# An index operation between the gathers of the first block, and four looked-up features in each later block

**Profile.** How to read it: one execution, slowest core, us unless ns; L and a number is a source line. 1 busy time by engine, 2 the same in 40 slices (tenths; PEclk the granted TensorE clock), 3 DMA queues, 4 the chain that set the end, 5 groups by cost and what they waited for, 6 DMA issues and landing times.

```text
span 404.0 us, 7422 instructions
## 1 busy us (share of the span) xinstructions
PE 374.3 (93%) x2864; PEld 315.2 (78%) x2864; DVE 271.2 (67%) x465; ACT 247.5 (61%) x400; POOL 240.7 (60%) x231
## 2 busy tenths in 40 slices
PE   0399888999999989999999999999999999999996
PEld 0387666887889867888889888888889888788894
DVE  4859997867665665958566666966665667564762
ACT  3366556737765786546765787556675787545542
POOL 6777778687777775687777772777777720000000
PEclk9889999999999999999999999999999999999999
DMA  7945678499866667597776657697776656686502
GB/s 234 297 136 161 199 202 228 140 268 307 266 175 199 184 181 228 167 288 223 245 228 200 211 182 220 204 303 229 219 227 199 181 179 196 221 284 181 176 17 101
DMA packets 33618, 83.68 MB, mean 207 GB/s; under 512 B 6640, under 2 KB 12976, under 8 KB 33072
## 3 DMA queue, kind: packets, MB, share of 16 engines
q1 hardware_dynamic: 26416, 75.86, 58.8%
q0 software_dynamic: 7168, 7.35, 9.0%
HBM read 74.90 MB, written 8.29 MB: 206 GB/s over the span
## 4 chain that ended last, share of the span: by engine, by line
PE 77%; DVE 7%; DMA 5%; POOL 3%; ACT 3%; issue 3%; SPq 1%; DVEq 0%
PE h1p L683 16%; PE h1p L685 15%; PE h1p L684 15%; PE misc L752 4%; PE misc L676 4%; PE misc L678 4%; PE misc L677 4%; PE misc L685 3%; PE misc L683 3%; PE misc L684 3%; POOL emb L428 3%; PE misc L720 2%; DMA emb<-tables_dram,idx 2%; PE misc L708 2%; DVE wsplit L566 2%
## 5 line engine op out<-in xcount | busy, mean ns | idle before, releaser
L428 POOL DMA_INDIRECT emb<-tables_dram,idx x224 | 239.9, 1071 | 84.4 <-issue 65.8
L566 DVE TENSOR_TENSOR wsplit<-wraw,wsplit 128x512 fp32r<-128x512 f32 (+1 forms) x224 | 144.4, 687 | 68.3 <-ACT wsplit L446 67.3
L446 ACT CAST wsplit<-wraw 128x1024 fp32r<-128x1024 f32 (+1 forms) x112 | 117.2, 1049 | 39.1 <-PE h1p L685 23.2
L683 PE MATMUL h1p<-wsplit,xhi 128*128 128x512 f32 x256 | 105.3, 411 | 0.0
L685 PE MATMUL h1p<-wsplit,xhi 128*128 128x512 f32 x256 | 102.0, 398 | 0.4 <-issue 0.4
L684 PE MATMUL h1p<-wsplit,xlo 128*128 128x512 f32 x256 | 101.7, 397 | 0.0
L458 ACT COPY z<-misc 64x256 f32<-64x256 f32 (+1 forms) x120 | 46.5, 387 | 19.9 <-DVE xlo L572 18.8
L685 PEld LDWEIGHTS h1p<-wsplit,xhi 128*128 128x128 f32 x256 | 48.6, 190 | 11.7
L683 PEld LDWEIGHTS h1p<-wsplit,xhi 128*128 128x128 f32 x256 | 48.7, 190 | 11.0 <-issue 0.6
L684 PEld LDWEIGHTS h1p<-wsplit,xlo 128*128 128x128 f32 x256 | 48.9, 191 | 9.9
L676 PE MATMUL misc<-h1hi,wsplit 128*128 128x256 f32 x128 | 36.4, 284 | 0.7 <-issue 0.7
(11 more groups left out here) (48 smaller groups left out, 454.6 us busy)
## 6 DMA issues: line engine op xcount, KB each, us to landing
wraw<-w_dram SPq DMA_DIRECT2D x96, 512.0 KB
wraw<-w_dram SPq DMA_DIRECT2D x16, 500.0 KB
wraw<-tables_dram SPq DMA_DIRECT2D x8, 512.0 KB
gram_scratch<-dg SPq DMA_DIRECT2D x4, 1024.0 KB, 5.1
out_dram<-res SPq DMA_DIRECT2D x16, 250.0 KB, 2.4
emb<-tables_dram,idx POOLq DMA_INDIRECT x224, 3.8
xb<-xt_dram SPq DMA_DIRECT2D x8, 256.0 KB, 4.9
gc<-gram_scratch SPq DMA_DIRECT2D x16, 64.0 KB, 3.4
```

Of the source, the lines that this page charges most:

```text
L428: nc.gpsimd.indirect_dma_start(emb[:, n % 2, k, t, f * D:(f + 1) * D], None, tables, bass.IndirectOffsetOnAxis(ap=idx[:, BT * n + t, 2 * k ...
L446: nc.scalar.copy(whi(u % RING, w), wraw[:, u % RAWS, 0:w]).then_inc(s_whi, 1)
L566: last = nc.vector.tensor_tensor(wlo(u % RING)[:, part], wraw[:, u % RAWS, part], whi(u % RING)[:, part].bitcast(fp32), ALU.subtract)
L683: nc.tensor.matmul(dst, hi, whi(slot)[:, cols], start=start, stop=False, skip_group_check=True)
```

**Old kernel.**

| what | before |
|---|---|
| time, median of 3 | 407.5 us |
| time of the profiled execution | 405.77 us |
| its span in the profile | 404.0 us |
| TensorE matmul busy | 374.3 us (93%), 2864 instructions |
| VectorE busy | 271.2 us (67%), 465 |
| ScalarE busy | 247.5 us (61%), 400 |
| GpSimd busy | 240.7 us (60%), 231 |
| gathers, busy on GpSimd | 239.9 us, 224 of them |
| share of the chain that ended last | TensorE 77%, VectorE 7%, DMA 5%, GpSimd 3% |

**Reference program.**

```python
F = 32; V = 1000; D = 64; B = 1024
H1, H2, OUT = (1024, 512, 1000)
e = emb_tables[jnp.arange(F)[None, :], x]           # (1024, 32, 64)
gram = jnp.einsum('bid,bjd->bij', e, e)
iu, ju = jnp.triu_indices(F, k=1)
cross = gram[:, iu, ju]                             # (1024, 496)
h = jnp.concatenate([e.reshape(B, F * D), cross], axis=1)
h = jax.nn.relu(h @ W1 + b1)                        # 2544 -> 1024
h = jax.nn.relu(h @ W2 + b2)                        # 1024 -> 512
logits = h @ W3 + b3                                # 512 -> 1000
return jax.nn.sigmoid(logits)
```

**Modification.** In the first block GpSimd writes an index pattern of 256 columns into a scratch tile before each gather of a first feature (but the very first gather), and waits for it: 21 such operations among 44 gathers. In each later block tile 14 is looked up as well as tile 15, so 14 tiles are gathered there in place of 15, and 53 tiles in place of 56 in all. The order of the items in the later blocks moves with it.

```diff
-GT = 15
-LOOKED_UP = ((11, 12, 13, 14, 15),) + ((15,),) * (BLOCKS - 1)
+GT = 14
+LOOKED_UP = ((11, 12, 13, 14, 15),) + ((14, 15),) * (BLOCKS - 1)
...
     def later_block(n):
-        yield from emb(n, 15)
+        yield from emb(n, 14)
...
         yield ("th", n - 1, 3)
+        yield ("ones", n, 1, 0, VC)
         yield from l2(n - 1, 0)
         yield ("tr", n, 2)
         yield from emb(n, 2)
         yield from l2(n - 1, 1)
+        yield ("look", n, 15)
         yield from emb(n, 3)
         yield from l2(n - 1, 2)
         yield ("tr", n, 3)
         yield from emb(n, 4)
         yield from l2(n - 1, 3)
         yield ("tr", n, 4)
-        yield from emb(n, 5)
+        yield from emb(n, 15)
         yield from l3(n - 1, 0)
         yield ("tr", n, 5)
-        yield from emb(n, 6)
+        yield from emb(n, 5)
+        yield from l3(n - 1, 1)
         yield ("tr", n, 6)
-        yield from l3(n - 1, 1)
-        yield ("tr", n, 7)
-        yield from emb(n, 7, 8)
+        yield from emb(n, 6, 7)
...
         yield ("pairs", n)
         if more:
-            yield ("look", n + 1, 15)
+            yield ("look", n + 1, 14)
...
-    done = (("gram", 0), ("emb", 0, 9), ("pair", 0, 1), ("emb", 1, 15), ("emb", 1, 1), ("l2", 0, 1), ("l2", 0, 2)) if n == 1 else \
-        (("gram", n - 1), ("emb", n - 1, 11), ("emb", n - 1, 14), ("pair", n - 1, 3), ("emb", n, 1), ("l2", n - 1, 1),
-         ("l2", n - 1, 2))
+    done = (("gram", 0), ("emb", 0, 9), ("pair", 0, 1), ("emb", 1, 14), ("l2", 0, 0), ("look", 1, 15)) if n == 1 else \
+        (("gram", n - 1), ("emb", n - 1, 11), ("pair", n - 1, 0), ("emb", n, 14), ("l2", n - 1, 0), ("look", n, 15))
...
+        gap = sb("gap", [P, 256], i32)
...
+            gaps = 0
             for g, (n, k, t, f) in enumerate(gathers):
...
+                if n == 0 and g > 0 and f == 0:
+                    gaps += 1
+                    nc.gpsimd.iota(gap[:], [[1, 256]], base=0, channel_multiplier=0).then_inc(s_gap, 1)
+                    pool.wait_ge(s_gap, gaps)
```

More of the change, by code:

```diff
@@ L102, in products @@
         yield ("gram", n)
-        yield from emb(n, 5 if n == 0 else 9)
+        yield from emb(n, 5 if n == 0 else 8)
         yield ("rest", n)
-        yield from emb(n, 6 if n == 0 else 10)
+        yield from emb(n, 6 if n == 0 else 9)
         if more:
             yield ("ones", n + 1, 0, 0, VC)
-        yield from emb(n, 7 if n == 0 else 11)
+        yield from emb(n, 7 if n == 0 else 10)
         yield ("move", n)
-        yield from emb(n, 8 if n == 0 else 12)
+        yield from emb(n, 8 if n == 0 else 11)
         yield from l3(n - 1, 2)
-        yield from emb(n, *((9, 10) if n == 0 else (13,)))
+        yield from emb(n, *((9, 10) if n == 0 else (12,)))
         yield ("pairs", n)
         if more:
-            yield ("look", n + 1, 15)
+            yield ("look", n + 1, 14)
         if n > 0:
-            yield from emb(n, 14)
+            yield from emb(n, 13)
         if more:
@@ L244, in recsys_kernel @@
         s_hot = sem("s_hot")
-        s_emb = [[sem(f"s_emb{i}_{m}") for m in range((GT + 1) // 2)] for i in range(2)]
+        s_gap = sem("s_gap")
+        s_emb = [[sem(f"s_emb{i}_{m}") for m in range(GT // 2)] for i in range(2)]
         s_raw = [sem(f"s_raw{r}") for r in range(RAWS)]
```

**Estimate beforehand.** TensorE was taken to set the pace over most of the span, GpSimd's gathers in the first block. 407.5 + 8 + 5 - 1.5 is 419 us, set to 417 for partial hiding; 8 chances in 10 for 408 to 422 us.

**After the run.** Run time went up by 2.0%.

The changed kernel takes 416.37 us (median of 10 runs, 414.55 to 417.91) against 407.74 us for the kernel before (10 runs, 406.48 to 409.48). The ratio is 1.0204, 95% interval 1.0178 to 1.0231: it is 8.6 us slower. The two profiled executions lie further apart than that, 404.0 and 416.3 us of span (405.77 and 418.3 us of time): the one of before was 2 us under its median, the one of after 2 us over. Neither is among the ten.

The account below looks back on a forecast made before the run.

Parts of the forecast that it names:

- index operations that delay the gathers of the first block: First block, GpSimd: 21 operations of 0.35 to 0.6 us each put the last gather 5 to 12 us later, likeliest 8.
- one more look-up in each later block: TensorE, three later blocks: 16 matmuls come in, two transposes fall away; 1.6 us more per block, 5 us in all.
- a wait that falls away: Second block: TensorE's 1.52 us wait for the last gathered tile is given back; later blocks show no such wait.
- VectorE had room for the comparisons: Later blocks: VectorE, 67% busy, has room for eight more comparisons per block; a local wait of some tenths is possible.
- The step that failed: First block: nothing there can take up the last gather's delay of 5 to 12 us, 8 us in the likeliest case.
- The 2 us that were taken off: First block, GpSimd: part of the index operation may hide in the 0.30 us between gathers, so 417 us, not 419.
- The way to the other side: Start: pauses shorten the first transposes' 6.1 us wait and later gathers; about 404 us. Faster by over 0.5%: 0.13.

**Why the prediction was right.**

The forecast was 417 us, slower for two reasons: index operations that delay the gathers of the first block, 8 us, and one more look-up in each later block, 5 us, of which a wait that falls away gives 1.5 back. That made 419 us, and 2 us were taken off because a part of the index operations may hide. The measured time is 416.37 us and both reasons hold, but the larger of the two terms was set too high, and what was taken off for it was about right in size and not in its reason.

**The main cause of the loss is that the index operations delay the gathers that pace the first block.** With the 21 operations added to the kernel before and nothing else changed it takes 412.55 us against 407.38 us, 5.2 us of the 8.6. GpSimd issues the first block's 44 gathers one behind the other with 0.30 us between them, and an operation of 256 columns takes 0.35 to 0.49 us. On averages of three traces each (the kernel before twice and the one with the look-ups alone; the changed kernel, the one with the index operation alone and the changed one with extra matmuls in two waits), the last gather of the first block is issued at 62.7 us without the operations and at 70.9 us with them, 8.2 us later, and the first pairwise products begin 6.2 us later. The length of the operation sets the loss: with the look-ups there, 0, 8 and 256 columns took 411.05, 413.06 and 416.37 us; without them, 0, 256 and 512 columns took 407.4, 412.55 and 418.78 us. TensorE's waits for gathers are a poorer sign: 16.0 and 17.0 us in two kernels with the operations, but 8.9 and 14.4 us in two executions of the kernel before.

**The second cause is the additional look-up, 3.7 us by itself** (411.05 us against 407.38 without the index operations; interval 2.9 to 5.3 us, from the ratios 1.0072 and 1.0130). The third and the fourth block's stretches grow by 1.5 and 1.7 us. This is what TensorE's rows give: sixteen matmuls, 1.9 us together, come in, and two transposes of at most 0.3 go out, so little is left for the new order of the items to explain, which no run changes alone. The forecast had 1.6 us for a block and 5 in all. The stretch up to the second block's products grows by 0.15 us alone, as forecast, because the wait of 1.52 us for that block's last gathered tile is gone. The forecast's net, 5 less 1.5, is 3.5 us. VectorE had room for the comparisons: no new wait for it shows in the later blocks.

**The two parts add up**: 5.2 + 3.7 = 8.9 us, measured 8.6.

**What was mis-sized: the index operation, 8 us forecast and 5.2 measured.** By its own runs alone that is not beyond doubt (four runs, interval 3.7 to 8.5 us). But the whole change costs at most 9.4 us and the look-ups without the index operations at least 2.9, which leaves 6.5 us at most; from that kernel to the changed one it is 5.3 us.

The step that failed was that nothing in the first block could take up the later gathers. The delay on GpSimd was as forecast, 8.2 us, but the products moved by 6.2 only, so 2.1 us were taken up behind the last gather's issue. Of these, 1.5 us lie between that issue and the last transposes: 3.2 to 4.9 us in the three traces without the operations, 2.4 to 2.9 with them. The last gather landed sooner, 2.4 us after its issue with the index operation alone against 3.1 and 4.2 us in two traces without it. The other 0.5 us lie between those transposes and the products, where one of the traces without the operations had a lower clock behind its wait of 2.35 us. The long wait moved ahead to the transposes before the last ones (4.7 us with the index operation alone, 4.2 in the changed kernel), and the last ones had nothing left to wait for there. Why the last gather lands sooner is not shown. With 512 columns it took 3.3 us, a wait of 2.99 us stood ahead of the last transposes again, and the time rose by 6.2 us where 4.4 had been reckoned one for one; four runs on each side do not settle that difference.

**The 2 us that were taken off were partly luck.** They stood for index operations that hide in the 0.30 us between two gathers. There only some 0.03 us of each hid, 0.6 us in all. That the total came within 1 us of the measured time is due to what was taken up elsewhere.

**The single trace misled in the other direction.** By the two profiled executions alone the first block lost 9.6 us. A second trace of the same kernel before had its products at 71.9 us and not 68.9; the first was an execution of 2 us under the median. On averages of three traces the first block lost 6.2 us, near the 5.2 of the timed runs.

**TensorE's clock is not the reason for the changed kernel's loss.** Behind its waits of 3.24 and 4.23 us for gathers in the first block, TensorE's matmuls of 512 columns started every 0.43 us in place of every 0.23, for about 5 and 4 us. The granted clock was 0.50 from 46.0 to 50.5 us and from 70.5 to 74.4 us, the lower of its two levels (1.2 GHz). That is about 4.3 us of longer matmuls. Windows of the changed kernel (length, TensorE, weight load, VectorE, ScalarE and GpSimd busy, granted clock, DMA share, GB/s):

```profile
20.00:41.00 21.00, 18.48 (x87) 15.44 (x88) 15.39 (x30) 11.31 (x22) 17.17 (x20) 1.00 0.41 118
41.00:57.00 16.00, 11.37 (x47) 8.94 (x45) 13.18 (x28) 7.12 (x12) 13.07 (x16) 0.79 0.71 216
57.00:79.00 22.00, 17.40 (x110) 14.03 (x114) 14.88 (x28) 11.95 (x23) 17.54 (x21) 0.84 0.53 153
```

With extra matmuls in those two waits the matmuls behind them ran at full speed, and the kernel took 416.79 us, no less than without them. From the fifth to the last transposes TensorE won 1.9 us, and then waited for the last gather again. A lower clock behind the last of the waits is another matter, since no further gather hides it: with 512 columns, and with the look-ups alone, it put about 1 us between the last transposes and the products. The Trainium skill, page "TensorE: Matmul & The Clock Gate", section "Wait — 56ns, not 53.3ns?", gives 426.7 ns from start to start at 512 columns at the lower level and 215.7 ns at the upper one; the trace agrees at the lower (0.43 us) and shows a little more at the upper (0.23 us), and the measurement decides.

**The way to the other side did not come about.** Pauses were to let gathers and weight loads get out of each other's way and shorten the first wait of 6.1 us. It was 6.8 us in the changed kernel, and 4.3 and 3.7 us in two others with the same pauses, against 6.1, 6.4 and 5.5 us in three traces without them. So it may have been shorter in some executions, but the block was later all the same. The gathers did not get shorter: the first 44 were busy 46.4 us before and 49.0 us after (46.0 to 48.4 us in the other traces).

What stays open is how a pause changes the time that a gather takes to land. It was 3.5 us for the 40th gather in the changed kernel and 4.8 with operations of 8 columns, and for the last one 2.4 to 4.2 us; no run isolates it.

**What to carry to other kernels.**

An engine that is only 60% busy can still pace a stage: GpSimd's gathers stood one behind the other in the first block with 0.30 us between them, and 8.0 us of operations put between them delayed the last gather by 8.2 us and the kernel by 5.2 us. Before gathers are traded for matmuls, look at whose wait ends last in each stage: in the two last blocks TensorE never waited for a gather, so each look-up cost its full 1.5 to 1.7 us there. Take two traces of a kernel before you size a term of a few us from one stage of it.

**What the runs showed of the hardware.**

The first block with the same work, in two executions of the kernel before and one of the kernel with the look-ups alone, began its products at 68.85, 71.92 and 71.15 us. In the second its first 44 gathers were busy 1.9 us longer than in the first (one took 2.48 us in place of 1.19), and the last one was issued 1.7 us later. In the third the last gather took 4.2 us to land in place of 3.1, and TensorE ran at a granted clock of 0.50 for 2.5 us behind that wait. What makes one execution differ from the other is not shown.

VectorE's work is longer beside the index operation too. Its 40 comparisons of the first block took 488 ns on average before and 550 ns after, 2.5 us in all. Over all traces the mean rises with the operation's length: 488, 491 and 496 ns without it, 492 with 8 columns, 525, 536 and 550 with 256, and 579 with 512. VectorE in the changed kernel:

```profile
37.08 1.11 DVE L648 TENSOR_SCALAR hot<-xb,vals 128x512 fp32r<-128x512 int32 x2
```

GpSimd at the same time, in the same kernel:

```profile
37.42 0.48 POOL L426 IOTA gap<- 128x256 int32 x1
```

And the same pair of comparisons in the kernel before:

```profile
35.12 0.97 DVE L641 TENSOR_SCALAR hot<-xb,vals 128x512 fp32r<-128x512 int32 x2
```

The pair of comparisons is 0.14 us longer and the index operation 0.13 where they meet (it takes 0.35 us at its shortest). The Trainium skill, page "SBUF — State Buffer", section "SBUF: two separate sides", says that VectorE in some of its modes and GpSimd share a pair of ports, held by one of them for a whole instruction. The longer operations fit with that; no run here shows which of the two held the other up, or by what rule.
